# The order of the work ahead of the steady part, one routed rounding on ScalarE, and the shared roundings of the later tiles on VectorE

### What does this kernel compute?

```python
# x: (32, 128, 128); fside: (32, 1, 128, 16) is both u and v; cond: (32, 128)
def layer0(x):
    z1 = einsum('bfi,bir->bfr', x, v) / 128
    z  = einsum('bfr,bor->bfo', z1, u) / 16
    return x + gelu_erf(x @ W.T + fc_bias + z + cond)
def layer1(x):                      # 4 experts (128 -> 512 -> 128) and one shared
    gate_in = concat(mean(x), mean(head+proprio), mean(wrist+proprio))
    logits  = (gate_in @ gate_w + gate_b) * (1 + scale(cond)) + shift(cond)
    w_be    = softmax, best 2 of 4, normalised
    out = sum_e w_be[:, e] * mask[e] * (gelu_tanh(x @ ew1[e] + eb1[e]) @ ew2[e] + eb2[e])
    return x + out + gelu_tanh(x @ sw1 + sb1) @ sw2 + sb2
```

### Which lines change?

- `gelu` made the high part of the first two blocks of every shared step by a second activation on ScalarE. It now does so for tiles 0 to 2 alone; from tile 3 on, VectorE makes all of it, in two casts of two blocks each. The wait of the shared `gelu` for `down_ok` stays.
- At step 2, which is (0,1), ScalarE makes the weighted high part (`routed_high`, 4 activations, behind gelu(2)), and VectorE only the low part.
- In front: the splits of the weights 2 to 4 of the list, and of the segment sums, stand earlier; `x1_high(1)` stands behind the last layer-0 gelu; gate_tanh(0) ahead of gelu(1). On VectorE, split(0) stands ahead of the ranking of the gates and split(1) ahead of their weights. logits(0) stands in the middle of up(1).
- `gate_weights` has one operation less.

```diff
             def gelu(k):
-                    if s == 0 and c < CH // 2:
+                    if s == 0 and c < CH // 2 and t < HALF_HI:          # HALF_HI = 3
                         ins = nc.scalar.activation(hs_hi[:, k % 2, c, :], up_bank(k, c), ACT.Gelu_apprx_tanh,
                                                    bias=b1_col[:, s, c:c + 1])
                     ins.then_inc(h_ok, 1)
+            def routed_high(k):                                          # ACT_HI = (2,)
+                t, s = STEPS[k]
+                a, z = SPAN[s]
+                act.wait_ge(h_ok, CH * (k + 1))
+                act.wait_ge(w_ok, 1)
+                act.wait_ge(down_ok, k - 1)
+                for b in range(NB):
+                    c = slice(b * L + a, b * L + z)
+                    nc.scalar.activation(hs_hi[:, k % 2, :, c], h[:, k % 3, :, c], ACT.Copy,
+                                         scale=w_be[:, t * NB + b, s - 1:s]).then_inc(act_hi_ok, 1)
...
             weight_high(WEIGHTS[0])
+            weight_high(WEIGHTS[1])
             for t in range(NA):
                 if t + 2 < NA:
                     xT_copy(t + 2)
                     fT_copy(t + 2)
                 gelu0(t)
-                if t in (1, 2):
-                    x1_high(t - 1)
-                if t < NA - 1:
-                    weight_high(WEIGHTS[t + 1])
+                if t == 1:
+                    x1_high(0)
+                if t < 2:
+                    weight_high(WEIGHTS[t + 2])
+            x1_high(1)
             act.wait_ge(b1_ok, 1)
             gelu(0)
+            gate_tanh(0)
             gelu(1)
-            gate_tanh(0)
             for n in WEIGHTS[4:6]:
                 weight_high(n)
             for k in range(2, K):
                 gelu(k)
+                if k in ACT_HI and k == 2:
+                    routed_high(k)
...
             up(0)
-            up(1)
+            up(1, range(CH // 2))
             logits(0)
+            up(1, range(CH // 2, CH))
...
                 if s == 0:
-                    nc.vector.tensor_copy(hs_hi[:, k % 2, CH // 2:, :], h[:, k % 3, CH // 2:, :]).then_inc(shared_hi_ok, 1)
+                    for c in range(CH // 2 if t < HALF_HI else 0, CH, 2):
+                        nc.vector.tensor_copy(hs_hi[:, k % 2, c:c + 2, :], h[:, k % 3, c:c + 2, :]).then_inc(shared_hi_ok, 1)
...
-                        nc.vector.tensor_scalar(hs_hi[:, k % 2, :, c], h[:, k % 3, :, c],
-                                                w_be[:, t * NB + b, s - 1:s], None, ALU.mult).then_inc(hi_ok, 1)
+                        if k not in ACT_HI:
+                            nc.vector.tensor_scalar(hs_hi[:, k % 2, :, c], h[:, k % 3, :, c],
+                                                    w_be[:, t * NB + b, s - 1:s], None, ALU.mult).then_inc(hi_ok, 1)
...
                 if t == 0:
                     time_gate()
                     weight_low(WEIGHTS[0])
+                    weight_low(WEIGHTS[1])
                 if t == 1:
-                    weight_low(WEIGHTS[1])
+                    weight_low(WEIGHTS[2])
                     gate_matrices()
+                    segment_sums(0, 1)
                 if t == 2:
                     x1_low(0)
+                    segment_sums(1, 2)
+                    weight_low(WEIGHTS[3])
                 residual(t)
                 if t == 2:
                     output_rows()
-                    x1_low(1)
-                    dve.wait_ge(bias_in, 16 * 3)
-                    modulation()
-                    weight_low(WEIGHTS[2])
-            segment_sums(0, 4)
+            x1_low(1)
+            segment_sums(2, 4)
             gate_in(0)
+            dve.wait_ge(bias_in, 16 * 3)
+            modulation()
             read_logits(0)
+            gate_maximum(0)
+            split(0)
             gate_ranks(0)
-            split(0)
+            split(1)
             gate_weights(0)
-            weight_low(WEIGHTS[3])
-            split(1)
             weight_low(WEIGHTS[4])
             weight_low(WEIGHTS[5])
```

More of the change, by code:

```diff
@@ L52, in build @@
     UP = len(RING)
+    HALF_HI = 3
+    ACT_HI = (2,)
     with ExitStack() as ctx:
@@ L171, in build @@
             sem("tanh_g_ok"), sem("w_ok"), sem("bias2_ok"), sem("x1b_ok"))
-        shared_hi_ok = sem("shared_hi_ok")
+        shared_hi_ok, act_hi_ok = sem("shared_hi_ok"), sem("act_hi_ok")
         up_ps, h_ok, hi_ok, lo_ok, down_ok = sem("up_ps"), sem("h_ok"), sem("hi_ok"), sem("lo_ok"), sem("down_ok")
@@ L464, in _ @@
                 gelu(k)
+                if k in ACT_HI and k == 2:
+                    routed_high(k)
+                if k - 1 in ACT_HI and k - 1 > 2:
+                    routed_high(k - 1)
                 if k in (2, 3):
@@ L566, in layer0, with up @@
                 last.then_inc(y_ps, 1)
-            def up(k):
+            def up(k, chunks=range(CH)):
                 t, s = STEPS[k]
@@ L573, in up @@
                     pe.wait_ge(x1_lo_ok, t + 1)
-                for c in range(CH):
+                for c in chunks:
                     n = CH * k + c
@@ L773, in split @@
                 if s == 0:
-                    nc.vector.tensor_copy(hs_hi[:, k % 2, CH // 2:, :], h[:, k % 3, CH // 2:, :]).then_inc(shared_hi_ok, 1)
+                    for c in range(CH // 2 if t < HALF_HI else 0, CH, 2):
+                        nc.vector.tensor_copy(hs_hi[:, k % 2, c:c + 2, :], h[:, k % 3, c:c + 2, :]).then_inc(shared_hi_ok, 1)
                     for c in range(0, CH, 2):
-                        if c == CH // 2:
+                        if t >= HALF_HI:
+                            dve.wait_ge(shared_hi_ok, 2 * t - HALF_HI + c // 2 + 1)
+                        elif c == CH // 2:
                             dve.wait_ge(shared_hi_ok, t + 1)
@@ L781, in split @@
                     return
-                before_k = sum(NB for j in range(k) if STEPS[j][1] > 0)
+                before_k = sum(NB for j in range(k) if STEPS[j][1] > 0 and j not in ACT_HI)
                 group = NB // 2 if k == K - 1 else NB
@@ L787, in split @@
                         c = slice(b * L + a, b * L + z)
-                        nc.vector.tensor_scalar(hs_hi[:, k % 2, :, c], h[:, k % 3, :, c],
-                                                w_be[:, t * NB + b, s - 1:s], None, ALU.mult).then_inc(hi_ok, 1)
+                        if k not in ACT_HI:
+                            nc.vector.tensor_scalar(hs_hi[:, k % 2, :, c], h[:, k % 3, :, c],
+                                                    w_be[:, t * NB + b, s - 1:s], None, ALU.mult).then_inc(hi_ok, 1)
                     for b in range(first, first + group):
                         c = slice(b * L + a, b * L + z)
-                        dve.wait_ge(hi_ok, before_k + b + 1)
+                        if k in ACT_HI:
+                            dve.wait_ge(act_hi_ok, NB * ACT_HI.index(k) + b + 1)
+                        else:
+                            dve.wait_ge(hi_ok, before_k + b + 1)
                         nc.vector.scalar_tensor_tensor(hs_lo[:, k % 2, :, c], h[:, k % 3, :, c],
@@ L867, in gate_in @@
                 n = GATES[g][1] - GATES[g][0]
-                dve.wait_ge(segsum_ok, NSEG * (g + 1))
+                dve.wait_ge(segsum_ok, NSEG * (g + 3))
                 linked(nc.vector.tensor_tensor(gate_terms[:, :, b, :],
@@ L879, in read_logits, with gate_maximum @@
                                         ).then_inc(logit_read, 1)
-            def gate_ranks(g):
+            def gate_maximum(g):
                 b = batches(g)
@@ L889, in gate_ranks @@
                                         ALU.subtract).then_inc(logit_x_ok, 1)
+            def gate_ranks(g):
+                b = batches(g)
+                HB = b.stop - b.start
                 logit_e = logit[:, b, :].unsqueeze(3).to_broadcast([128, HB, E, E])
@@ L905, in gate_weights @@
                 linked(nc.vector.tensor_scalar(denom[:, b, :], tanh_g[:, b, :], -1.0, 1.0, ALU.mult, ALU.add))
-                nc.vector.tensor_scalar(numer[:, b, :], tanh_g[:, b, :], 1.0, None, ALU.add)
                 linked(nc.vector.reciprocal(denom[:, b, :], denom[:, b, :]))
-                linked(nc.vector.tensor_tensor(numer[:, b, :], numer[:, b, :], denom[:, b, :], ALU.mult))
+                linked(nc.vector.scalar_tensor_tensor(numer[:, b, :], tanh_g[:, b, :], 1.0, denom[:, b, :],
+                                                      ALU.add, ALU.mult))
                 nc.vector.tensor_reduce(sum_all[:, b], numer[:, b, :], AX.X, ALU.add)
@@ L997, in _ @@
                 if g is not None:
+                    gate_maximum(g)
                     gate_ranks(g)
```

### What did one profiled run look like?

How to read it: one execution, slowest core, us unless ns; L and a number is a source line. 1 busy time by engine, 2 the same in 40 slices (tenths; PEclk the granted TensorE clock), 3 DMA queues, 4 the chain that set the end, 5 groups by cost and what they waited for, 6 DMA issues and landing times.

```text
span 250.8 us, 3424 instructions
## 1 busy us (share of the span) xinstructions
PE 234.3 (93%) x1194; PEld 197.1 (79%) x1194; DVE 196.8 (78%) x450; ACT 147.5 (59%) x287; POOL 17.1 (7%) x46
## 2 busy tenths in 40 slices
PE   8997769999899998999899998998999999999994
PEld 7884549788688876888788876886888779899883
DVE  0468899998698746976779976995799969779862
ACT  4589956635977098653977179543754175554511
POOL 8000000004000020002000020002000020020000
PEclk9999979999999999999999999999999999999999
DMA  6892000000010000100001000100010000100101
GB/s 195 239 291 90 1 1 0 3 0 0 0 44 0 0 0 4 42 0 1 3 0 42 0 3 1 42 0 3 0 42 0 3 0 1 43 3 0 42 0 42
DMA packets 11256, 7.40 MB, mean 29 GB/s; under 512 B 3776, under 2 KB 10600, under 8 KB 11240
## 3 DMA queue, kind: packets, MB, share of 16 engines
q1 hardware_dynamic: 10760, 7.07, 9.3%
q0 software_dynamic: 192, 0.03, 0.2%
q10 hardware_dynamic: 288, 0.10, 0.1%
HBM read 5.09 MB, written 2.10 MB: 29 GB/s over the span
## 4 chain that ended last, share of the span: by engine, by line
PE 70%; ACT 15%; DVE 11%; issue 3%; POOL 0%; DVEq 0%; ACTq 0%; POOLq 0%
PE ps L494 21%; PE ps L496 20%; PE ps L495 19%; ACT h L415 5%; ACT hs_hi L418 2%; ACT L415 2%; ACT L396 2%; ACT W_raw L401 2%; PE ps L551 2%; DVE hs_lo L779 2%; DVE hs_lo L793 2%; PE ps L500 2%; PE ps L512 2%; PE ps L543 1%; PE ps L634 1%
## 5 line engine op out<-in xcount | busy, mean ns | idle before, releaser
L415 ACT ACTIVATE h<-ps,b_col 128x512 f32<-128x512 f32 (+1 forms) x160 | 92.4, 645 | 63.9 <-PE ps L496 60.8
L793 DVE SCALAR_TENSOR_TENSOR hs_lo<-h,w_be,hs_hi 128x512 fp32r<-128x512 f32 (+1 forms) x128 | 76.4, 661 | 0.0
L494 PE MATMUL ps<-x_hi,W_hi 128*128 128x512 f32 (+1 forms) x160 | 64.5, 403 | 7.3 <-ACT hs_hi L418 4.3
L494 PE MATMUL ps<-hs_hi,W_hi 128*128 128x512 f32 (+2 forms) x164 | 60.1, 366 | 4.6 <-DVE hs_lo L779 3.6
L496 PE MATMUL ps<-hs_lo,W_hi 128*128 128x512 f32 (+2 forms) x164 | 59.8, 364 | 0.0
L788 DVE TENSOR_SCALAR hs_hi<-h,w_be 128x512 fp32r<-128x512 f32 (+1 forms) x128 | 48.4, 443 | 14.4 <-ACT h L415 7.8
L495 PE MATMUL ps<-hs_hi,W_lo 128*128 128x512 f32 (+2 forms) x164 | 59.4, 362 | 0.0
L496 PE MATMUL ps<-x_lo,W_hi 128*128 128x512 f32 (+1 forms) x160 | 58.5, 366 | 0.0
L495 PE MATMUL ps<-x_hi,W_lo 128*128 128x512 f32 (+1 forms) x160 | 58.5, 365 | 0.0
L494 PEld LDWEIGHTS ps<-x_hi,W_hi 128*128 128x128 f32 x160 | 30.3, 189 | 19.1 <-ACT hs_hi L418 9.8
L494 PEld LDWEIGHTS ps<-hs_hi,W_hi 128*128 128x128 f32 x164 | 31.1, 190 | 9.7 <-issue 4.4
(11 more groups left out here) (118 smaller groups left out, 173.8 us busy)
## 6 DMA issues: line engine op xcount, KB each, us to landing
W_raw<-in_L_cond_ew SPq DMA_DIRECT2D x8, 256.0 KB, 6.7
out<-x_tok SPq DMA_DIRECT2D x7, 256.0 KB, 2.1
x_tok<-in_x SPq DMA_DIRECT2D x3, 512.0 KB, 6.0
x_tok<-in_x SPq DMA_DIRECT2D x2, 256.0 KB, 3.4
W_raw<-in_L_cond_sw SPq DMA_DIRECT2D x2, 256.0 KB, 4.0
out<-x_tok SPq DMA_DIRECT2D x2, 128.0 KB, 1.7
F_pad<-in_fside_Bx1x1024x SPq DMA_DIRECT2D x2, 64.0 KB, 6.0
W_raw<-in_L_cond_W ACTq DMA_DIRECT2D x1, 64.0 KB, 3.0
```

The lines of the kernel that those rows point to most:

```text
L415: ins = nc.scalar.activation(span(h[:, k % 3, c, :], s), up_bank(k, c), ACT.Gelu_apprx_tanh, bias=b1_col[:, s, c:c + 1])
L494: nc.tensor.matmul(dst, w_hi, m_hi, start=start, stop=False)
L793: nc.vector.scalar_tensor_tensor(hs_lo[:, k % 2, :, c], h[:, k % 3, :, c], w_be[:, t * NB + b, s - 1:s], f32(hs_hi[:, k % 2, :, c]), ALU.m ...
```

### How fast was the old version?

| | before |
|---|---|
| median of 3 runs | 254.76 us |
| the profiled execution's own time | 253.06 us |
| its span | 250.8 us |
| PE busy | 234.3 us (93%) |
| DVE busy | 196.8 us (78%) |
| ACT busy | 147.5 us (59%) |
| POOL busy | 17.1 us (7%) |
| chain that ended last | PE 70%, ACT 15%, DVE 11%, issue 3% |

### What was predicted before the run?

TensorE was taken to bound the kernel nearly everywhere, so only its gaps could be won: 254.8 - 3.5 (shared steps) - 1.0 (front) = 250.3 us, rounded up to 250.5 us, range 247.8 to 252.9.

### What happened to the run time?

The kernel now needs 2.6% less time.

| | before | after |
|---|---|---|
| median | 254.5 us (253.98 to 254.84, 4 runs) | 247.38 us (246.74 to 247.79, 4 runs) |
| the profiled execution's own time | 253.06 us | 247.07 us |
| its span | 250.8 us | 244.8 us |

The ratio is 0.9743, with a 95% interval of 0.9712 to 0.9773: 5.8 to 7.3 us faster. The median lies 0.4 us under the low end of the forecast range, 247.8 us. The forecast started from 254.76 us, and the ratio applied to that gives 248.2 us, just inside the range.

What follows compares the result with a forecast made beforehand.

Steps and rivals of the forecast that it cites:

- What bounds the kernel: Whole kernel: TensorE bounds it nearly everywhere, so only its gaps can be won.
- The main cause: Shared steps: second activations of 0.68 us each delay the gelus that free PSUM banks; removing both saves some 3.5 us.
- The step that failed: Shared steps from the fourth tile: 0.8 + 0.3 us in each of three, 0.3 us in the last two, some 3.5 us.
- VectorE's part: Shared steps: one more VectorE cast of 0.69 us, starting over 1 us sooner, down some 4 us after its split; counted nothing.
- The 0.2 us that the prediction added to its sum: End of the sum: 250.3 us rounded up a little to 250.5 us, as VectorE is the busier engine afterwards.
- its way to a slower kernel: gelu(3) waiting behind routed_high costs 3 us; VectorE turns critical in the late gates, ending at 256 us; chance of slower 0.05.
- The front: Before the steady part: split(0) about 4 us sooner, but gelu(3) waits behind routed_high; down(2) near 43.9 us, 1.0 us counted.

### Why the prediction held in its direction and fell short in size

**What bounds the kernel.** The prediction said that TensorE is the limit and that only its gaps can be won. That held: TensorE was 93% busy before and 95% after, with nearly the same busy time (234.3 and 233.5 us).

**The main cause.** It said that the second gelu activations on ScalarE hold back TensorE in the shared steps, and that dropping them from the fourth tile on is most of the gain. That held: with this part alone the kernel took 248.8 instead of 254.4 us, 5.6 of the 7.1 us. In these steps ScalarE waits idle for 6.8 us (6.0 us in the last two), until an earlier down product ends, and then has four gelus, their second activations and, where a layer-0 tile is due, two table loads and a layer-0 gelu in one row before the banks that TensorE wants come free. That row was 1.17 us shorter with two activations less, and each such tile became 1.0 to 1.2 us shorter. With one of the two left on ScalarE the tiles got 0.5 to 0.6 us shorter, half. With the wait for that down product taken away as well, so that ScalarE starts 3.4 us earlier, the kernel took 244.7 us and TensorE waited for ScalarE no more behind the third tile.

The Trainium skill, page "ScalarE: Activation LUTs", section "What ACT_TABLE_LOAD costs", says 0.28 us plus 0.833 ns per element for an activation whose bias is a column operand of one element per partition, and that activations in a row overlap by about 0.093 us; by its figures that is an estimate of 0.61 us from one to the next with 512 elements. The trace has 0.57 to 0.59 us, a little less, and the table load of 1.28 us agrees with the page's 1283 ns.

**The step that failed** is the size of this term: "about 0.8 + 0.3 us in each of the three shared steps with layer-0 work still behind them, and about 0.3 us in the last two, in all some 3.5 us". It measured 1.17, 1.18, 1.17, 1.02 and 1.06 us, 5.6 us in all. The term doesn't even add up in its own numbers: 3 times 1.1 and 2 times 0.3 is 3.9 us (3.6 us if the 0.3 us is for both of the last two). It also misses idle time that the profile does print: in each of the last two steps TensorE has a gap of 0.71 and one of 0.20 us, 0.9 us and not 0.3 in each, and the printed waits for ScalarE behind 70 us fell from 4.6 to 0.4 us, by 4.2 us. The rest, 1.4 us, no sum of printed idle times holds, and the term was such a sum. The idle time printed in front of a matmul undercounts a wait: the modelled ends of the matmuls overlap the next one, so a row that starts 0.59 us behind its forerunner instead of 0.23 shows only 0.20 us of idle time, and the matmul after it is again 0.1 us late. By starts, the two gaps of the last two steps are 0.9 and 0.35 us beyond the even spacing. The right price stood in the prediction as the work taken off, "some 1.3 us of ScalarE" per step by the durations of the rows, or 1.16 us from start to start, on a chain that runs without a pause from its release to the second table load.

**VectorE's part.** The prediction counted nothing for VectorE's added cast, since the down product comes some 4 us behind its split. To count nothing was right: the two casts take 1.29 us instead of 0.69, but the first begins 2.46 us behind ScalarE's release instead of 3.62, and behind 70 us TensorE waits for VectorE only in the very last step, 0.9 us in all, as before. The room was smaller than said, though: in the first of the five steps down began 3.3 us behind the end of its split before and 2.7 us after, in the fourth 2.3 and 1.8 us. The 0.2 us that the prediction added to its sum for VectorE's load were not needed, and its way to a slower kernel, VectorE turning critical in the late gates, did not come about.

**The front.** The prediction said that VectorE's split of the first step comes some 4 us sooner but that only 1 us of it stays: the routed rounding on ScalarE waits for the gate weights, and the gelu of step 3, which frees the PSUM banks of the up product of step 4, stands behind it. It put the down product of step 2 at about 43.9 us, a TensorE gap of about 3 us near 39 us, and perhaps half clock behind it. The trace of the changed kernel has all of that: the split 4.2 us sooner, that down product at 43.93 us, a gap of 2.56 us at 39 to 41.7 us, matmuls 0.43 us apart behind it. With the gelu of step 3 (and the rounding of inputs and weights behind the gelu of step 2) put ahead of the routed rounding, the kernel took 244.2 instead of 247.4 us, so the order on ScalarE is what held back the front's gain. The front alone measured 1.5 us (1.0 to 2.0), against 1.0 forecast, which is the low end of that interval. A term for the clock in the old front was missing in the sum, and it may be the difference: 14 of 20 runs of the kernel before had a mean granted clock of 0.984 to 0.986 and took 254.7 us in the median, the others 0.992 or more and 253.3 us, and no run with the new front was below 0.990. The one trace of the kernel before is of the second kind, so this part is argued from the counts and not shown.

Whether the routed rounding of this one step on ScalarE is worth anything in the changed kernel stays open: with it back on VectorE the kernel took 247.2 us, the same within the interval. The Trainium skill, page "Perfetto Trace Analysis", section "Optimizing Scalar/DVE Operations", says that with VectorE saturated some of its work may go to ScalarE, and that an engine that isn't saturated can still cause bubbles on others. The second half is what this case shows: ScalarE was 59% busy and VectorE 78%, and work moved from the idler to the busier of the two gave 5.6 us, as TensorE was waiting for the idler one.

### What carries over to other kernels?

Price a waiting chain by the work on it, from its release to the wait that it ends in, and not by the idle time printed ahead of the waiting engine; where the chain has no pause in it, as here, each operation taken off it counts in full, by its distance from start to start. Ask what released the chain as well: a wait that an engine inherited from an operation that it no longer does (here for a buffer that it no longer writes) can be worth as much as the operation: 2.7 us here, beside 5.6 us for two activations. When work moves to an engine for its idle time, look at what stands behind it in that engine's order: an early wait on a late value blocks all of it, and putting the next gelu ahead of it was worth 3.2 us here.

### What did the runs show of the hardware that was not expected?

The same gap doesn't always bring the half clock, and the half clock doesn't always cost time. The changed kernel's trace has half clock behind its gap of 2.56 us. The kernel without the gelu's wait for down is the same in front, and its trace has the same gap but full clock behind it, 0.23 us from one matmul of 512 columns to the next:

```profile
42.36 0.43 PE L515 MATMUL ps<-x_hi,W_hi 128*128 128x344 f32 x1 [2.57 <-ACT h L419]
...
44.51 0.39 PE L517 MATMUL ps<-hs_lo,W_hi 128*128 128x512 f32 x1
44.74 0.39 PE L515 MATMUL ps<-hs_hi,W_hi 128*128 128x512 f32 x1
...
48.22 0.63 PE L533 MATMUL ps<-pairs,x_tok 128*128 128x128 f32 x4 [1.25 <-ACT W_raw L387]
```

It gained nothing by that: TensorE then waited 1.25 us for ScalarE, and its row at 48.22 us stands at 47.67 us in the changed kernel, 0.55 us apart, where the two traces were already 0.67 us apart ahead of the gap (37.87 and 38.54 us). So the half clock lay off the path there. The clocks of the runs agree: two of the four runs of the changed kernel kept a mean clock of 1.0 and were no quicker (247.7 and 247.8 us) than the two with 0.991 and 0.990 (247.1 and 246.7 us).

In the old front the clock seems to cost time. Of 20 runs of the kernel before that stand beside these experiments, 14 had a mean granted clock of 0.984 to 0.986 and a median of 254.7 us, and 6 had 0.992 or 0.993 and a median of 253.3 us; its profiled execution (253.06 us) was of the second kind. Of the 26 runs with the new front none was below 0.990. No run of the first kind of the kernel before was traced. A trace at 0.983 is that of the kernel with one of the two second activations left on ScalarE, which has the old front: beside the stretch at 30 to 40 us it has half clock at 25.6 to 28.4 us too, behind a distance of 1.90 us from start to start at 22.5 us that the kernel before has as well, without the drop. Both stretches there (us; busy PE, PEld, DVE, ACT, POOL; PEclk; DMA share, GB/s), and the first one in the kernel before:

```profile
20.00:30.00 10.00, 8.30 (x29) 6.09 (x28) 8.27 (x24) 9.97 (x20) 0.53 (x1) 0.83 0.04 13
30.00:40.00 10.00, 6.77 (x24) 5.17 (x23) 9.59 (x22) 5.20 (x11) 0.00 (x0) 0.83 0.00 2
```

```profile
20.00:30.00 10.00, 8.16 (x34) 5.46 (x32) 8.99 (x27) 9.97 (x20) 0.53 (x1) 1.00 0.06 20
```

In the new front the longest distance in that stretch is 1.11 us. That the drop there comes with the longer gap is a guess from these counts; no run tried it by itself. The two levels, 2.4 and 1.2 GHz, are those that the Trainium skill names on its page "TensorE: Matmul & The Clock Gate", section "What's actually happening", and the distances of 0.23 and 0.43 us with 512 columns agree with them.
